# TensorE issues the rope round behind the value products of its slot instead of in front of them

**Trace summary.** One profiled execution on the slowest core, in us unless ns is written; L12 is line 12 of the kernel. 1 busy time (PEld: TensorE's weight loads), 2 busy tenths in 40 slices (PEclk: granted clock), 3 DMA queues, 4 the chain that ended last, 5 costly groups with the idle time before them and its releaser, 6 DMA issues.

```text
span 1071.0 us, 16612 instructions
## 1 busy us (share of the span) xinstructions
PE 1015.8 (95%) x5550; PEld 662.0 (62%) x5550; DVE 855.2 (80%) x1337; ACT 765.9 (72%) x1227; POOL 789.1 (74%) x451
## 2 busy tenths in 40 slices
PE   5969999999999999999999999999999898799998
PEld 5957655565555655555455555555555445778887
DVE  5768998898899898989899989898889893454343
ACT  3567888787887897887788888888888665352342
POOL 2242597989799989979999999999999766340400
PEclk9899999999999999999999999999999899899999
DMA  9552102211212121212011111121412015620000
GB/s 273 188 200 60 45 21 61 60 50 35 62 50 66 49 57 36 75 46 63 20 59 35 60 31 55 49 59 38 143 50 57 21 30 179 211 79 21 20 18 23
DMA packets 81748, 73.77 MB, mean 69 GB/s; under 512 B 21472, under 2 KB 70112, under 8 KB 81408
## 3 DMA queue, kind: packets, MB, share of 16 engines
q1 hardware_dynamic: 78720, 65.11, 19.9%
q0 software_dynamic: 1824, 5.78, 1.5%
q10 hardware_dynamic: 1120, 1.84, 0.5%
HBM read 40.58 MB, written 15.07 MB: 52 GB/s over the span
## 4 chain that ended last, share of the span: by engine, by line
PE 67%; POOL 9%; issue 6%; DVE 5%; ACT 3%; DMA 3%; SPq 0%; POOLq 0%; DVEq 0%; ACTq 0%
PE ps L1455 28%; PE ps L1492 18%; POOL acc L1686 6%; PE ps L413 5%; PE ps L1442 3%; PE ps L356 3%; PE ps L433 3%; PE ps L1482 2%; PE ps L1471 2%; DMA wt_lo_first<-ffn_scratch 1%; DVE ring L1544 1%; PE ps L1508 1%; PE ps L1457 1%; DVE top L1560 1%; DVE act_lo L321 1%
## 5 line engine op out<-in xcount | busy, mean ns | idle before, releaser
L1686 POOL TENSOR_TENSOR acc<-acc,ring 128x1024 f32<-128x1024 f32 x203 | 487.4, 2401 | 28.7 <-ACT ring L1631 10.3
L1631 ACT ACTIVATE ring<-ring 128x1024 f32<-128x1024 f32 x272 | 288.0, 1062 | 81.5 <-DVE ring L1544 80.2
L1544 DVE TENSOR_TENSOR ring<-ring,ps 128x1024 f32<-128x1024 f32 x272 | 325.1, 1206 | 4.8 <-PE ps L1482 1.2
L1626 ACT ACTIVATE ring<-ps 128x512 f32<-128x512 f32 x544 | 296.0, 596 | 29.9 <-DVE top L1560 16.6
L1560 DVE TENSOR_TENSOR top<-ps,top 128x512 f32<-128x512 f32 x420 | 278.9, 685 | 38.6 <-PE ps L1455 26.6
L1492 PE MATMUL ps<-ring,KN 128*64 128x512 f32 x1088 | 267.6, 611 | 3.1 <-ACT Osb L1637 3.1
L1455 PE MATMUL ps<-QH,k_hi 128*128 128x512 f32 x544 | 239.3, 440 | 8.7 <-ACT ring L1626 7.5
L1455 PE MATMUL ps<-QL,k_hi 128*128 128x512 f32 x544 | 214.3, 394 | 0.0
L1455 PE MATMUL ps<-QH,k_lo 128*128 128x512 f32 x544 | 213.0, 392 | 0.0
L1455 PEld LDWEIGHTS ps<-QH,k_hi 128*128 128x128 f32 x544 | 102.5, 188 | 130.9 <-issue 79.9
L1492 PEld LDWEIGHTS ps<-ring,KN 128*64 128x64 f32 x1088 | 65.6, 137 | 114.8 <-issue 96.6
(11 more groups left out here) (195 smaller groups left out, 1276.9 us busy)
## 6 DMA issues: line engine op xcount, KB each, us to landing
XW<-XS SPq DMA_DIRECT2D x128, 64.0 KB, 1.9
Qf<-RS SPq DMA_DIRECT2D x128, 64.0 KB, 2.0
o_scratch<-Osb SPq DMA_DIRECT2D x32, 256.0 KB, 2.2
RB<-r_scratch SPq DMA_DIRECT2D x62, 128.0 KB, 2.9
outputs_first<-o_scratch SPq DMA_DIRECT2D x12, 512.0 KB, 7.5
RT<-in_rope_q_dram SPq DMA_DIRECT2D x15, 256.0 KB, 3.2
QS<-qt_scratch SPq DMA_DIRECT2D x14, 256.0 KB, 3.1
X<-in_L_attn_x_dram SPq DMA_DIRECT2D x4, 512.0 KB, 9.2
```

The source lines that it names most:

```text
L1544: v.tensor_tensor(piece, piece, ps[:, MB:MB + 2, :], ALU.subtract).then_inc(shifted, 1)
L1626: e.activation(ring[:, PLACE[n], o, :], ps[:, bank_of("score", n, o), :], ACT.Copy).then_inc(copied, 1)
L1631: e.activation(piece, piece, ACT.Exp, scale=SCALE).then_inc(probs_ready, 1)
L1686: e.tensor_tensor(a, before, ring[:, PLACE[m], :, :], ALU.add).then_inc(probs_summed, 1)
```

**Starting point.**

- median of 3 runs: 1073.81 us
- profiled execution, its time: 1072.77 us
- its span: 1071.0 us
- PE busy: 1015.8 us (95%)
- DVE busy: 855.2 us (80%)
- POOL busy: 789.1 us (74%)
- ACT busy: 765.9 us (72%)
- 100 to 800 us: PE, DVE, POOL, ACT busy: 692.36, 627.45, 638.24, 573.90 us

**Computes.**

```python
q_c = _rmsnorm(x @ wq_down.T, q_norm_w)                      # rank 128
q_nope = (q_c @ wq_up.T).reshape(bs, seq_len, H, NOPE)       # 128 per head
q_pe = (q_c @ wq_rope.T).reshape(bs, seq_len, H, ROPE)       # 64 per head
kv_c = _rmsnorm(x @ wkv_down.T, kv_norm_w)                   # rank 64
...
q_pe = _apply_rope(q_pe, cos, sin)
...
scores = jnp.einsum('bqhd,bkhd->bhqk', q, k) * scale
scores = jnp.where(causal[None, None], scores, -jnp.inf)
probs = jax.nn.softmax(scores.astype(jnp.float32), axis=-1).astype(q.dtype)
out = jnp.einsum('bhqk,bkhv->bqhv', probs, v).reshape(bs, seq_len, H * VDIM)
return out @ wo.T
```

**Change tried.** TensorE's loop over the slots issues the value products (`weigh`) first and the rope rounds (`project`) after them. The order in which the banks rotate and the order on the other engines stay as they are.

```diff
                             turn(k)
                         for k in spread_in[n]:
                             spread(k)
+                        for m in used_in[n]:
+                            weigh(m)
                         for r in projected_in[n]:
                             project(r)
-                        for m in used_in[n]:
-                            weigh(m)
                         for k in summed_in(n):
                             sum_columns(k)
```

**Forecast.** The prediction took TensorE as the bound, its work unchanged, and added 2 us from ScalarE's later queries to 1073.8 us: 1075.8, rounded to 1075.5 us, range 1070.5 to 1081.5.

**Outcome.** The edit cost 1.1% of the run time.

With the rope round behind the value products the kernel takes 1085.28 us (median of 4 runs, 1083.95 to 1086.84). The kernel before took 1073.45 us (median of 4 runs, 1070.80 to 1074.95). The ratio is 1.0113 with a 95% interval of 1.0089 to 1.0138: slower by about 12 us. The profiled execution of the changed kernel took 1086.84 us and has a span of 1085.0 us.

A forecast was written before the change was run, and what follows sets the result against it.

The forecast's parts named there:

- TensorE bounds the loop: In the stretch where the change acts, TensorE is busy nearly all the time; no instruction is removed and its total work stays.
- about 30 of the 60 rounds share a slot with value products: Products come in about every second slot, so 30 of 60 rope rounds are touched, each ready 1.94 us later.
- VectorE would wait about 1.1 us in each touched round: Touched rounds end 2.90 us after the scores, VectorE's maxima about 1.8 us after; VectorE waits about 1.1 us.
- this wait would be absorbed: VectorE's 1.1 us waits vanish: it already idles 34.4 us on TensorE's scores, and next products are two slots of scores away.
- the later rotated queries would lengthen ScalarE's wait for them by 7.8 us: Half of ScalarE's 8 waits for rotated queries grow, 4 x 1.94 = 7.8 us; a quarter, 2 us, reaches TensorE.
- a wait of TensorE costs its own length and no more: In the sum, TensorE's only added cost is 2 us passed on from ScalarE's waits; its total work stays.
- the sum is 1075.5 us: Whole kernel: 1073.8 + 2 = 1075.8, rounded to 1075.5 us.
- The way to the other side: First score matmul behind products takes 0.50 us, others 0.39 to 0.40; hiding 0.1 us 30 times gives 1070.8 us; faster: 0.20.

**Why the prediction was wrong.**

The main cause of the 12 us: where a slot has both, the change hands the round to its readers later by about the 1.94 us that the products take, and VectorE and ScalarE, which work in a fixed order, carry this delay to the PSUM banks for which TensorE waits. It is shown by the run that left five of a round's six matmuls in front of the products and held back only the last one with its signal: it took 1081.72 us, and the kernel before 1072.73 us beside it, with losses in the same slots. TensorE's new order by itself costs next to nothing: in most of these slots the slot became 0.11 us longer and the next one 0.10 us shorter.

- That TensorE bounds the loop, and that the change takes nothing off its work: right. Its instructions are the same.
- That about 30 of the 60 rounds share a slot with value products and so are touched: 24 are.
- That VectorE would wait about 1.1 us in each touched round: right in size. Before, it waited for one round, 3.6 us; that wait stayed, and 22 more came, 30.9 us in all or 1.4 us each.
- That this wait would be absorbed, because VectorE stood idle on TensorE's scores for 34.4 us anyway: this is the step that failed. That idle time is a sum over the loop and not slack in the slots where a round comes late. In most touched slots the delay was indeed absorbed; behind eight of the 24 rounds it was not, and TensorE lost 0.8 to 2.7 us in one slot. Two of these places were followed in the timelines. In one, ScalarE had to round the late queries of an earlier round before it could copy out the scores, and TensorE waited 2.04 us for the bank instead of 1.09 us. In the other, VectorE waited 0.71 us for the round, its subtraction, ScalarE's exponential and its copy of the scores came late in turn, and two slots behind the round TensorE waited 0.82 us for the bank. What sets the eight apart from the rest is not shown for the other six. TensorE's waits for ScalarE's copies rose from 9.4 to 15.8 us between 75 and 900 us.
- That the later rotated queries would lengthen ScalarE's wait for them by 7.8 us, of which a quarter, 2 us, reaches TensorE: the way is there, the working was wrong. ScalarE's total wait for those DMAs fell, from 18.3 to 11.7 us; what counted was that single waits ended later than TensorE needed the bank. With ScalarE's rounding of the queries alone moved one slot later the changed kernel fell from 1085.28 to 1081.41 us. That makes some 4 us for this way, if the move does nothing else; it was not tried in the order of before.
- That a wait of TensorE costs its own length and no more (the sum has no term for anything else): wrong in the profiled execution. Behind its two longest new waits, 1.99 and 2.04 us, its granted clock fell to half, and the products took 3.46 and 3.60 us instead of 1.94 us. That is 3.2 us of the loss there. It is not the main cause: an execution with a granted clock of 0.984 over its span, against 0.980 in the profiled one and 0.985 in that of the kernel before, still took 1083.95 us.
- That the sum is 1075.5 us: its terms, 1073.8 and 2, make 1075.8; the slip decides nothing.
- The way to the other side, that the round behind the products hides the 0.1 us of the first score matmul: it only moved. That matmul took 0.40 us instead of 0.50 us, and the round in front of it 0.98 us instead of 0.88 us.

The Trainium skill says on the page "PSUM — Partial Sum Buffer", section "Engine vs sequencer instructions", that the queues of ScalarE, VectorE and GpSimd are strictly first in, first out. This trace agrees: at one late round VectorE stood 3.77 us before the round's multiplication and did its next subtraction only behind it.

What stays open: how the loss divides between VectorE's direct wait and the late queries, how many of the four timed executions of the changed kernel had the stretches at half clock, and what GpSimd's wait for the swapped rows (2.2 us before, 16.6 us after) adds. With GpSimd's sum of the rotated halves and everything behind it one slot later the kernel took 1088.81 us, which does not separate it. Nor do the runs with all readers of a round one slot later, 1117.64 us in the changed order and 1114.98 us in that of before: there TensorE waited 33.8 and 32.3 us for the round's own bank.

**What to carry to other kernels.**

When an instruction group moves behind another on the bounding engine, that engine's own work can stay the same, as here, and the price is then the delay of the group's result: follow each reader in its fixed order up to the next buffer for which the bounding engine waits, slot by slot. A sum of idle time on a reader is not slack at the places that matter. If results of two groups are due in one slot, the one with the longer chain of readers is the better candidate to go first; here that is the round, whose chain leads over VectorE, two DMAs, GpSimd and ScalarE, while the products had no reader in a hurry.

**What the runs showed of the hardware.**

- TensorE's granted clock fell to half, the 1.2 GHz level, behind single waits of 1.99 and 2.04 us, in a stretch in which it was busy for 95.09 of 100 us. At the place of the second one it did not fall behind a wait of 1.09 us in the kernel before, nor behind one of 1.64 us in the kernel with the last matmul of each round held back: there the products ran in 1.94 us. The Trainium skill, page "TensorE: Matmul & The Clock Gate", section "Part 1: The HAM clock gate", gives 1.2 and 2.4 GHz as the two levels; the products' 3.60 us against 1.94 us agree with that.
- The length of a single wait does not decide alone whether the clock falls. In the kernel with the last matmul held back, the granted clock was 1.00 from 830 to 842 us, although TensorE waited 2.36 us there:

```profile
838.89 0.50 PE L1459 MATMUL ps<-QH,k_hi 128*128 128x512 f32 x1 [2.36 <-ACT ring L1634]
...
839.78 1.94 PE L1496 MATMUL ps<-ring,KN 128*64 128x512 f32 x8
```
- Placing the round between the products of two steps made most of the slots concerned 0.35 us longer, with the same matmuls. A round right behind the products takes 0.98 us, and one right behind scores 0.88 us.
